# The low parts of block 0's tables, subtracted in pieces of 256 columns

## The diff under test

Each table's single subtraction of 1024 or 1280 columns becomes four or five subtractions of 256 columns, one after the other on VectorE. The semaphore is still raised once for a table, by the last of them.

```diff
             def split_low(j):
                 dve.wait_ge(high_done, j + 1)
-                part = slice(CHUNK_AT[j] * P, CHUNK_AT[j + 1] * P)
-                nc.vector.tensor_tensor(low[0:RP, part], raw[j], high[0:RP, part].bitcast(F32),
-                                        ALU.subtract).then_inc(low_done, 1)
+
+                for c0 in range(0, CHUNKS[j], 2):
+                    part = slice((CHUNK_AT[j] + c0) * P, (CHUNK_AT[j] + c0 + 2) * P)
+                    inst = nc.vector.tensor_tensor(low[0:RP, part], raw[j][:, c0 * P:(c0 + 2) * P],
+                                                   high[0:RP, part].bitcast(F32), ALU.subtract)
+                inst.then_inc(low_done, 1)
```

## The program it belongs to

```python
e = jnp.stack([tbl_f[ids[:, f]] for f in range(32)], axis=1)        # 2048 x 32 x 128
dot = jnp.einsum('bnd,bmd->bnm', e, e)
iu, ju = jnp.triu_indices(32, k=1)
z = dot[:, iu, ju]                                                   # 2048 x 496
h = jnp.concatenate([z, dense_ctx], axis=1)                          # 2048 x 512
h = jnp.maximum(h @ W_top1 + b_top1, 0.0)                            # 512 -> 512
h = jnp.maximum(h @ W_top2 + b_top2, 0.0)                            # 512 -> 256
y = h @ W_top3                                                       # 256 -> 1
```

## Where the time went without the edit

| what | value |
|---|---|
| median of 3 runs | 448.16 us (443.98 to 449.18) |
| profiled execution, its own time | 446.17 us |
| its span | 444.4 us |
| PE busy | 403.8 us (91%) |
| DVE busy | 276.1 us (62%), 848 instructions |
| ACT busy | 127.5 us (29%) |
| POOL busy | 310.4 us (70%) |
| DVE `low` L326 | 12 instructions, 1.21 to 1.49 us each, first start 11.9, last 43.2 us |

### One profiled run, no edit

How to read it: one execution, slowest core, us unless ns; L and a number is a source line. 1 busy time by engine, 2 the same in 40 slices (tenths; PEclk the granted TensorE clock), 3 DMA queues, 4 the chain that set the end, 5 groups by cost and what they waited for, 6 DMA issues and landing times.

```text
span 444.4 us, 15302 instructions
## 1 busy us (share of the span) xinstructions
PE 403.8 (91%) x6556; PEld 366.4 (82%) x6556; DVE 276.1 (62%) x848; ACT 127.5 (29%) x265; POOL 310.4 (70%) x324
## 2 busy tenths in 40 slices
PE   2698889999999999999999999999999999999575
PEld 1687788888988898888988899888988899898475
DVE  2997677993299545993299545993299545930000
ACT  2735322213321332223321332223321331224111
POOL 4787777777777777777777777777777777777000
PEclk9998999999999999999999999999999999999888
DMA  8977632733237232743236232743236231623230
GB/s 214 232 194 200 227 103 55 167 105 96 64 103 149 73 97 53 162 111 90 65 100 155 65 100 53 163 108 89 66 100 153 67 100 54 147 57 103 39 72 2
DMA packets 54163, 48.34 MB, mean 109 GB/s; under 512 B 42888, under 2 KB 43208, under 8 KB 54000
## 3 DMA queue, kind: packets, MB, share of 16 engines
q1 hardware_dynamic: 26728, 24.48, 20.2%
q0 software_dynamic: 10240, 20.99, 18.6%
q10 hardware_dynamic: 17160, 2.42, 3.4%
HBM read 39.40 MB, written 8.58 MB: 108 GB/s over the span
## 4 chain that ended last, share of the span: by engine, by line
PE 62%; DVE 25%; DMA 5%; SPq 2%; ACTq 2%; issue 1%; ACT 1%
PE looked L565 26%; DVE onehot L353 18%; PE hidden L604 14%; PE dots L594 11%; PE trans L578 6%; PE hidden L611 5%; DVE onehot L350 2%; DMA place<-tbl 2%; DVE low L326 2%; DMA first_rows_sb<-first_rows 2%; SPq L222 2%; ACTq L222 2%; PE hidden L619 1%; DVE dots_sb L361 1%; DMA pairs<-spread 1%
## 5 line engine op out<-in xcount | busy, mean ns | idle before, releaser
L291 POOL DMA_INDIRECT gathered<-tbl,rows_all x320 | 310.2, 969 | 101.7 <-issue 95.1
L565 PE MATMUL looked<-onehot,high 125*128 125x256 f32 x816 | 210.7, 296 | 17.0 <-DVE onehot L353 6.5
L353 DVE TENSOR_SCALAR_CACHE_REDUCE onehot<-row_sb 125x512 fp32r<-125x512 f16 (+1 forms) x364 | 219.5, 670 | 0.5
L565 PE MATMUL looked<-onehot,low 125*128 125x256 f32 x816 | 201.9, 285 | 0.0
L565 PEld LDWEIGHTS looked<-onehot,high 125*128 125x128 f32 x816 | 158.0, 194 | 26.0 <-DVE onehot L353 12.4
L565 PEld LDWEIGHTS looked<-onehot,low 125*128 125x128 f32 x816 | 158.4, 194 | 0.0
L449 ACT COPY embT<-looked 128x256 f32<-128x256 f32 x96 | 33.0, 393 | 140.5 <-PE looked L565 136.3
L441 ACT COPY embT<-trans 128x512 f32<-128x512 f32 x80 | 47.1, 589 | 67.7 <-PE trans L578 42.2
L604 PE MATMUL hidden<-pairs,place 128*128 128x256 f32 (+1 forms) x288 | 64.6, 375 | 0.4 <-DMA pairs<-spread 0.3
L594 PEld LDWEIGHTS dots<-embT 128*32 128x32 f32 x4096 | 46.3, 112 | 18.5 <-issue 11.7
L361 DVE COPY dots_sb<-dots 128x512 f32<-128x512 f32 x16 | 11.1, 691 | 79.6 <-PE dots L594 79.6
(11 more groups left out here) (30 smaller groups left out, 73.2 us busy)
## 6 DMA issues: line engine op xcount, KB each, us to landing
spread<-dots_sb SPq DMA_DIRECT2D x62, 128.0 KB
row_sb<-lookup_rows SPq DMA_DIRECT2D x14, 384.0 KB, 3.7
gathered<-tbl,rows_all POOLq DMA_INDIRECT x320
place<-tbl SPq DMA_DIRECT2D x9, 448.0 KB
pairs<-spread SPq DMA_DIRECT2D x56, 32.0 KB
pairs<-spread ACTq DMA_DIRECT2D x56, 32.0 KB
place<-tbl SPq DMA_DIRECT2D x3, 560.0 KB
place<-w SPq DMA_DIRECT2D x1, 1024.0 KB
```

The lines of the kernel that those rows point to most:

```text
L291: nc.gpsimd.indirect_dma_start(out=gathered[:, n % SLOTS, j, :], out_offset=None, in_=tables[f], in_offset=bass.IndirectOffsetOnAxis(ap=ro ...
L353: inst = nc.vector.tensor_scalar(ones, rows, float(c), None, ALU.is_equal, ALU.add, accum_out=marks[0:RP, mark:mark + 1])
L565: inst = nc.tensor.matmul(looked[i % BANKS][:, j - 2 * i, :], part[0:RP, cols], onehot[0:RP, place, j - 2 * i, :], start=(c == 0 and j == ...
```

## Expected

TensorE bounds most of the span, but in block 0 it waits on a chain through VectorE's in-order queue. 29 x 0.07 = 2.0 us on 448.2 gives about 450.2 us, range 446.8 to 453.4.

## Timing with the edit

With all runs of both kernels taken together, the changed kernel took 448.31 us (median of 22 runs, 443.43 to 452.78) and the kernel before 447.33 us (22 runs, 442.87 to 451.21). By the medians of all runs the difference is only 0.98 us, by their means 1.7 us, so the sign is better known than the size.

The account below looks back on a forecast made before the run.

Parts of the forecast that it names:

- the fixed price of 29 instructions: VectorE's chain before TensorE's last block 0 look-up: 7 x 3 + 4 + 4 = 29 added instructions cost 2.0 us.
- The price of a piece: On VectorE in block 0: 1.04 ns a column plus about 0.07 us fixed per instruction when back to back.
- The other bound of the forecast: On VectorE's chain in block 0: if nothing overlapped, 29 x 0.16 = 4.7 us added.
- ten in idle time of VectorE: Added instructions of tables 7, 8 and 10 fall into VectorE's idle time, 1.43 us before table 9's `low` alone.
- the delay reach the end nearly whole: Behind 46 us TensorE is the bound and cannot make up a late start: 448.2 + 2.0, about 450.2 us.
- The way to a gain that the forecast named: Block 0: GpSimd's descriptor work or 4.78 us transfers shrink by tenths, cancelling the cost, about 447 us; no separate chance given.

Follow-up runs that it names:

- run 22: Not a label: part of "run 22 times"; the kernel before, unchanged, was run 22 times, median 447.33 us (442.87 to 451.21).

## Afterwards

### Why the prediction was right: small, slower, by the fixed price of 29 instructions

**What made the kernel slower.** Cutting each of the twelve subtractions of block 0 into pieces of 256 columns adds 39 instructions to VectorE's in-order queue, and 29 of them stand on the chain that releases TensorE's last look-up of the block. Two tables cost the chain 2.27 us in 2 instructions before and 2.68 us in 8 after, 0.068 us for each added one; 29 x 0.068 = 2.0 us. From the first one-hot to the last look-up of block 0 the kernel before took 35.72 us, the changed one 37.98 and, in a second profile, 38.08 us: 2.3 us more. The transfers of the two raw tables that the chain waits for took 4.78 and 4.77 us before, 5.04 and 4.72 in the second profile of the changed kernel: another 0.2 us. The whole kernel became 0.66% slower (0.38 to 0.94%), 2.95 us (1.7 to 4.2), and that interval holds the 2.3 us; the means of all runs differ by 1.7 us.

**The price of a piece** was forecast at 0.07 us, from 1.14 us for 1024 columns back to back less 1.04 ns a column. It held: 0.068 us for each instruction added by the cut into 256 columns, 0.068 for those that a cut into 128 adds to these, and 0.072 for those that a cut into 64 adds again. The Trainium skill, Vector Engine (DVE) Microarchitecture Reference, "Measured stream behaviour on trn2", states 1.0417 ns a column and about 75 ns an instruction after queue overlap; the traces agree, with 0.068 to 0.072 us. The other bound of the forecast, 0.16 us for an instruction that overlaps with nothing, did not apply.

**Which pieces count.** The forecast put 29 on the chain and ten in idle time of VectorE. With 256 columns this is what the stage shows: 2.0 of the 2.3 us. With 23 added pieces of 128 columns on just the three tables that were called free, the last look-up started as early as before (35.57 us behind the first one-hot), so for that chain they are free. They were not free for the kernel, which lost 2.8 us (0.7 to 4.9): one gather of GpSimd took 5.42 us, and TensorE waited 4.5 us for gathered rows between 60 and 120 us, a wait that the kernel before does not have there.

**Most of the late start is not made up.** TensorE is busy 91% of the span and runs block after block. The first look-up of block 1 that waits for VectorE's one-hots began at 61.24 us before and at 63.78 after, 2.5 us later. The forecast let the delay reach the end nearly whole. With all but the first 20 gathers left out of both kernels it did: 2.34 us in block 0 and 2.33 us in the seventh block. With all gathers, VectorE's second copy of `dots` (the results of half a block) in the seventh block began 377.48 - 10.48 = 367.00 us after the first one-hot before, and 379.05 - 10.33 = 368.72 us after: 1.7 us of the delay were left in the first profile. In the second it is 379.79 - 9.63 = 370.16 us, 3.2 us more than before, with a look-up of block 0 at the lower clock in it.

**The way to a gain that the forecast named** was that shorter VectorE instructions let GpSimd or the transfers run better, worth some 3 us. Half of it came true. Gathers did run more smoothly: before, three of block 0 took 1.97 us; after, none took more than 1.17. The timeline of POOL before:

```profile
18.59 1.97 POOL L291 DMA_INDIRECT gathered<-tbl,rows_all  x1 [0.31 <-issue]
...
23.65 1.97 POOL L291 DMA_INDIRECT gathered<-tbl,rows_all  x1 [0.30 <-issue]
...
411.41 0.94 POOL L291 DMA_INDIRECT gathered<-tbl,rows_all  x1 [0.30 <-issue]
```

Of the changed kernel, the same timeline:

```profile
19.57 1.04 POOL L291 DMA_INDIRECT gathered<-tbl,rows_all  x1 [0.30 <-issue]
...
407.98 0.94 POOL L291 DMA_INDIRECT gathered<-tbl,rows_all  x1 [0.30 <-issue]
```

GpSimd was through 3.4 us earlier (407.98 for 411.41), and TensorE's wait of 2.6 us for the last gather, which the kernel before had, is gone. How much of it came back to the kernel can't be told from single profiles, as the clock of the last stretch differs between them; the path through VectorE and TensorE had become longer, and the sum of both is the measured loss. The table transfers did not shrink: 4.83 us after, 4.77 before for the last. With all but the first 20 gathers left out of both kernels the stage grew by 2.34 us with the pieces, and the medians were 439.36 and 441.90 us: the loss needs no gather behind block 0's first half.

**What the forecast did not see** is how near a cliff the size of 256 lies. It spoke of short instructions only as a possible help to GpSimd ("gather" below is one instruction of GpSimd's queue that fetches rows of a table). Cut all twelve into pieces of 128 columns, the kernel lost 22.2 us (5.0%) where the price of the instructions gives 4.7, and into pieces of 64 columns 30.6 us (6.8%) where it gives 10.7. In these kernels one gather instruction of block 0 took 19.07 and 31.42 us, GpSimd's queue stayed late, and TensorE waited for gathered rows. With 128 columns on the nine tables of the chain alone, VectorE's last one-hots were 4.2 us later, about the price of the 67 added instructions, but the kernel lost 17.9 us. So "each added instruction costs 0.07 us and no more" is true at 256 columns and false at 128.

**Why the gather is held is not settled.** The long one of each kernel (5.42 to 31.42 us) ended 0.81 to 0.82 us after VectorE's first idle moment, in each of the four kernels that had such pieces and kept all gathers. But VectorE need not run dry. In the kernel before, the gather that began at 18.59 us ended at 20.56, 0.82 us after the end of the wide subtractions (17.39 + 2.35 = 19.74), while the one-hots already ran:

```profile
17.39 2.35 DVE L326 TENSOR_TENSOR low<-place,high 125x1024 fp32r<-125x1024 f32 x2
19.66 2.87 DVE L350 TENSOR_SCALAR onehot<-row_sb 125x512 fp32r<-125x512 f16 x8
```

The Trainium skill, SBUF — State Buffer, "SBUF: two separate sides", says that GpSimd can't write descriptors while VectorE runs an operation in a 2-port mode. The block 0 one-hots, 512 columns at a pitch of 0.35 us where the later form with an accumulator takes 0.61, may be such operations. They are no full explanation: gathers pass between them when the subtractions are wide or of 256 columns, and with pieces of 128 on the nine tables of the chain three gathers passed in 0.94 to 0.97 us while VectorE ran such pieces, before one was held 18.11 us. No run here took the one-hots away.

**The size of the total** was forecast at 450.2 us from a median of 448.16 over three runs; the changed kernel's median is 448.31. The kernel before, run 22 times, is at 447.33, so part of that difference was in the starting point. The stated range, 446.8 to 453.4 us, also holds the median of the kernel before, so a total inside it says little; what bears the forecast out is the stage, 2.3 us where it had 2.0.

### What to carry to other kernels

Splitting an instruction whose consumers still wait for the last piece lets none of them start earlier and adds a fixed price, here 0.07 us for each added piece on the chain; count the pieces on the chain by the transfers and look-ups that they release, not all of them. Before cutting finer, look at what a neighbour engine does meanwhile: the same cut one step finer cost nearly five times its arithmetic (22.2 us for 4.7), through an engine that does not even read the data. Where runs of one kernel spread more than the effect, measure the stage from its first to its last event in each profile, and let many runs decide only the sign.

### What the runs showed of the hardware

A gather instruction of GpSimd, 0.94 us as a rule, took 5.42, 18.11, 19.07 and 31.42 us while VectorE ran without a pause through one-hots and subtractions of 64 or 128 columns, and ended 0.81 to 0.82 us after VectorE's queue first ran dry. In these kernels others took 4.26 to 6.01 us, and some begun among pieces of 128 columns took 0.94. With pieces of 256 columns, in two profiles, none of block 0 took over 1.17 us; with 1024 columns the longest took 1.97 us.

Forty look-up matmuls took 5.04 us at full clock and 6.53 us where a stretch at the lower clock fell among them, in two executions of the same program. That is about 1.5 us of the spread between runs, not far from the size of the change's effect. A larger part lies in the last stretch: from the same event in the seventh block to the end it took 63.6 us in one execution and 68.3 in the other.

The 2048 small `dots` matmuls of four blocks kept TensorE busy 27.0 us while rows were gathered and 24.4 us in a kernel that leaves the later gathers out.
